# Row stage: where the softmax sums of 14 unit pairs are added up

## The diff under test

The exponentials of pairs 3, 5, 7 and 9 go to a new SBUF tile `ex`, with no sum on the way. Behind the bias of the pair two later, GpSimd adds their columns 137 to 272 onto 0 to 135, and then 69 to 136 onto 0 to 67. VectorE sums the 69 columns left, four pairs later in its order. VectorE alone sums pairs 1 and 11 as before, ScalarE the other eight.

```diff
--- before.py
+++ after.py
@@ -1421,7 +1421,8 @@
     PAIRS = tiles_of_sample()
     NP = len(PAIRS)
     MID = NP // 2
-    BY_VECTOR = (1, 4, 7, 10)
+    BY_VECTOR = (1, 11)
+    BY_POOL = (3, 5, 7, 9)
     LATER = 2
     col = lambda g, t, j: g * 9 + t * 4 + j
 
@@ -1437,6 +1438,9 @@
         nm = m.sb("nm", [128, 2, 27])
         nb = m.sb("nb", [128, 2, 27])
         ps = m.ps("ps", [128, 8, 512])
+        ex = m.sb("ex", [128, 2, len(BY_POOL), 2, N])
+        pool_summed = m.sem("pool_summed")
+        halved = m.sem("halved")
         sums = m.sb("sums", [128, 2, 27])
         zz = [sums[:, s, :] for s in range(2)]
         loaded = [m.sem(f"loaded{s}") for s in range(2)]
@@ -1454,6 +1458,7 @@
         row_max = m.sem("row_max")
         spread = Spread(m, ps, (6, 7), 3)
         sums_gap = m.sb("sums_gap", [128, 1])
+        pool_gap = m.sb("pool_gap", [128, 1])
         with nc.Block() as block:
 
             @block.sync
@@ -1470,6 +1475,7 @@
             def _(pool):
                 pool.memset(qL[:, :, :, :, :], 0.0).then_inc(zeroed, 1)
                 pool.wait_ge(zeroed, 1)
+                pool.memset(pool_gap[:, :], 0.0).then_inc(pool_summed, 2 * len(BY_POOL))
                 pool.wait_ge(mask_set, 2)
                 with pool.Fori(0, B // 2) as it:
                     for s in range(2):
@@ -1479,6 +1485,14 @@
                             pool.wait_ge(maxed, it * (2 * NP) + (n + 1))
                             pool.tensor_tensor(nb[:, s, at], nm[:, s, at], sc[:, ALPHA:ALPHA + 1].to_broadcast([128, len(pair)]),
                                                ALU.mult).then_inc(biased, 1)
+                            if p - 2 in BY_POOL:
+                                k = BY_POOL.index(p - 2)
+                                pool.wait_ge(summed[(n - 2) % 4], it * 7 + ((n - 2) // 4 + 1))
+                                pool.tensor_tensor(ex[:, s, k, :, 0:136], ex[:, s, k, :, 0:136], ex[:, s, k, :, 137:273], ALU.add
+                                                   ).then_inc(halved, 1)
+                                pool.wait_ge(halved, it * (4 * len(BY_POOL)) + (s * len(BY_POOL) + k) * 2 + 1)
+                                pool.tensor_tensor(ex[:, s, k, :, 0:68], ex[:, s, k, :, 0:68], ex[:, s, k, :, 69:137], ALU.add
+                                                   ).then_inc(halved, 1)
                             if (s, p) == (0, 1):
 
                                 ones = C["one"][:, 0:1].to_broadcast([128, PRODUCT_TILES // 16])
@@ -1544,7 +1558,13 @@
                                 v.wait_ge(exp_done, it * (2 * len(BY_VECTOR)) + (s * len(BY_VECTOR) + BY_VECTOR.index(u) + 1))
                                 v.tensor_reduce(zz[s][:, columns(PAIRS[u])], ps[:, bank_u:bank_u + 2, 0:N], AX.X, ALU.add
                                                 ).then_inc(summed[(n - LATER) % 4], 1)
+                            if p - 4 in BY_POOL:
+                                k = BY_POOL.index(p - 4)
+                                v.wait_ge(halved, it * (4 * len(BY_POOL)) + (s * len(BY_POOL) + k) * 2 + 2)
+                                v.tensor_reduce(zz[s][:, columns(PAIRS[p - 4])], ex[:, s, k, :, 0:69], AX.X, ALU.add
+                                                ).then_inc(pool_summed, 1)
                             if p == MID:
+                                v.wait_ge(pool_summed, it * (2 * len(BY_POOL)) + (2 + s) * len(BY_POOL))
 
                                 tail = NP * (1 - s) + BY_VECTOR[-1]
                                 v.wait_ge(summed[tail % 4], it * 7 + (0 if s == 0 else tail // 4 + 1))
@@ -1556,6 +1576,7 @@
                                     v.tensor_copy(C["zsum"][:, bass.ds(it * 54 + 27, 27)], zz[0]).then_inc(zz_kept[0], 1)
                 v.wait_ge(summed[(2 * NP - 1) % 4], B // 2 * 7)
                 v.wait_ge(summed[(NP + BY_VECTOR[-1]) % 4], B // 2 * 7)
+                v.wait_ge(pool_summed, (B + 2) * len(BY_POOL))
                 v.tensor_copy(C["zsum"][:, B * 27:(B + 1) * 27], zz[1])
 
             @block.scalar
@@ -1570,11 +1591,16 @@
                             n = NP * s + p
                             bank = 2 * (n % 4)
                             act.wait_ge(biased, it * (2 * NP) + (n + 1))
+                            if p in BY_POOL:
+                                act.wait_ge(pool_summed, it * (2 * len(BY_POOL)) + (s * len(BY_POOL) + BY_POOL.index(p) + 1))
                             for c, t in enumerate(pair):
                                 i = col(*t)
                                 scores = ps[:, bank + c, 0:N]
                                 if p in BY_VECTOR:
                                     ins = act.activation(scores, scores, ACT.Exp, bias=nb[:, s, i:i + 1], scale=alpha)
+                                elif p in BY_POOL:
+                                    ins = act.activation(ex[:, s, BY_POOL.index(p), c, :], scores, ACT.Exp,
+                                                         bias=nb[:, s, i:i + 1], scale=alpha)
                                 else:
                                     ins = act.activation(scores, scores, ACT.Exp, bias=nb[:, s, i:i + 1], scale=alpha,
                                                          accum_out=zz[s][:, i:i + 1])
```

## What the kernel has to compute

```python
attn = jnp.einsum('bhnd,bhmd->bhnm', fake_quant(q), fake_quant(k))
attn = attn * scale
attn = fake_quant(jax.nn.softmax(attn, axis=-1))
out = jnp.einsum('bhnm,bhmd->bhnd', attn, fake_quant(v))
```

## Baseline

| what | value |
|---|---|
| time, median of 3 runs | 1846.61 us (1846.56 to 1846.76) |
| the profiled execution's own time | 1845.87 us |
| its span | 1844.1 us |
| VectorE's sums (L1545), first and last start | 811.9 and 1205.4 us |
| busy from 937 to 1075 us: PE, DVE, ACT, POOL | 59.09, 128.94, 134.28, 45.55 us of 138 |
| granted TensorE clock there | 0.50 of full speed |
| all exponentials with a sum (L1579) | 608, mean 523 ns |
| all exponentials without one (L1577) | 256, mean 511 ns |
| ScalarE idle ahead of L1579 in the row stage | 15.6 us, of which 14.3 until the bias (L1480) |

### Its profile

One profiled execution on the slowest core, in us unless ns is written; L12 is line 12 of the kernel. 1 busy time (PEld: TensorE's weight loads), 2 busy tenths in 40 slices (PEclk: granted clock), 3 DMA queues, 4 the chain that ended last, 5 costly groups with the idle time before them and its releaser, 6 DMA issues. The chain is left out here.

```text
span 1844.1 us, 35921 instructions
## 1 busy us (share of the span) xinstructions
PE 1400.7 (76%) x10631; PEld 1047.7 (57%) x10631; DVE 1427.6 (77%) x3041; ACT 1264.1 (69%) x3048; POOL 471.2 (26%) x1051
## 2 busy tenths in 40 slices
PE   6999489999997377954444444449999949999977
PEld 5999378888886255721111111125555538888867
DVE  4788557776676487989999999989999947887861
ACT  1776344444443386979999999959999936777752
POOL 6211211111110000223333333326666700010100
PEclk9999789999999688975555555559999969999998
DMA  8877100000000033731011111013333362222210
GB/s 184 242 232 243 45 1 7 11 10 10 10 11 11 20 104 101 261 132 37 27 37 37 34 30 37 27 54 102 100 100 101 89 216 69 67 84 67 69 39 4
DMA packets 88777, 141.13 MB, mean 77 GB/s; under 512 B 12968, under 2 KB 70267, under 8 KB 88577
## 3 DMA queue, kind: packets, MB, share of 16 engines
q1 hardware_dynamic: 84545, 128.36, 24.1%
q0 software_dynamic: 3552, 11.53, 1.9%
q10 hardware_dynamic: 608, 0.31, 0.1%
HBM read 94.36 MB, written 45.80 MB: 76 GB/s over the span
## 5 line engine op out<-in xcount | busy, mean ns | idle before, releaser
L1513 PE MATMUL rw_ps<-rw_qk 32*128 32x273 bf16 x768 | 138.1, 404 | 222.5 <-DVE rw_sums L1545 139.1
L1579 ACT ACTIVATE rw_ps<-rw_ps,rw_nb 128x273 f32<-128x273 f32 x608 | 290.5, 523 | 15.6 <-POOL rw_nb L1480 14.3
L1538 DVE TENSOR_REDUCE rw_nm<-rw_ps 128x2 f32<-128x546 f32 x448 | 292.4, 698 | 11.0 <-PE rw_ps L1513 11.0
L1870 ACT ACTIVATE pr_e<-pr_ps 128x819 f32<-128x819 f32 x288 | 234.0, 854 | 31.1 <-PE pr_ps L1814 22.5
L1513 PEld LDWEIGHTS rw_ps<-rw_qk 32*128 32x128 bf16 x768 | 39.6, 99 | 320.7 <-DVE rw_sums L1545 154.2
L1946 DVE TENSOR_SCALAR pr_p<-pr_e 128x822 bf16<-128x822 f32 x288 | 178.2, 665 | 22.3 <-ACT pr_e L1870 12.8
L1579 ACT ACTIVATION_READ_ACCUMULATOR rw_ps<-rw_ps,rw_nb 128x1 f32 x608 | 163.7, 269 | 0.0
L1814 PE MATMUL pr_ps<-pr_q,raw_tiles 128*128 128x273 bf16 x864 | 151.4, 285 | 12.0 <-DMA pr_q<-kept_QK 11.5
L1480 POOL TENSOR_TENSOR rw_nb<-rw_nm,c_sc 128x2 f32<-128x2 f32 x448 | 86.1, 194 | 268.5 <-DVE rw_nm L1538 268.5
L377 PE MATMUL im_psx<-im_weff,im_xt 120*128 120x193 f32 x784 | 136.9, 334 | 0.7 <-DVE im_bias L400 0.7
L377 PEld LDWEIGHTS im_psx<-im_weff,im_xt 120*128 120x128 f32 x784 | 131.5, 194 | 1.0 <-DVE im_bias L400 1.0
(11 more groups left out here) (407 smaller groups left out, 3579.4 us busy)
## 6 DMA issues: line engine op xcount, KB each, us to landing
im_xt<-in_xcol SPq DMA_DIRECT2D x49, 480.0 KB, 5.7
kept_QK<-qk_qko SPq DMA_DIRECT2D x64, 205.5 KB, 2.0
rw_qk<-kept_QK SPq DMA_DIRECT2D x32, 411.0 KB
raw_tiles<-kept_QK SPq DMA_DIRECT2D x128, 51.4 KB, 1.8
pr_q<-kept_QK SPq DMA_DIRECT2D x32, 205.5 KB, 2.6
qz_yt<-kept_Y SPq DMA_DIRECT2D x32, 204.8 KB
out_hin<-kept_H SPq DMA_DIRECT2D x26, 252.0 KB, 3.2
out<-out_out SPq DMA_DIRECT2D x26, 252.0 KB, 3.1
```

The lines of the kernel that those rows point to most:

```text
L1513: ins = pe.matmul(ps[:, bank + c, 0:N], qk[r, s, 0, g, t * 128:(t + 1) * 128], qk[r, s, 1, g, 0:N], start=True, stop=True)
L1538: v.tensor_reduce(nm[:, s, columns(pair)], ps[:, bank:bank + w, 0:N], AX.X, ALU.max, negate=True).then_inc(maxed, 1)
L1579: ins = act.activation(scores, scores, ACT.Exp, bias=nb[:, s, i:i + 1], scale=alpha, accum_out=zz[s][:, i:i + 1])
L1870: act.activation(e[:, w % 3, :, 0:N], ps[:, 3 * at:3 * at + 3, 0:N], ACT.Exp, scale=alpha).then_inc(exp_done[at], 1)
```

## Measured

Change in run time: +0.59%.

The changed kernel takes 1857.92 us (median of 4 runs, 1853.41 to 1859.58) against 1846.59 us before. The ratio is 1.0059, with a 95% interval of 1.004 to 1.0079: slower by 11 us.

What follows compares the result with a forecast made beforehand. ScalarE was the tightest engine, with GpSimd becoming the pace through pairs 5 to 11. Per sample 0.6 us lost against 0.4 gained, 0.2 x 32 = 6 us slower: 1853 us, 8 chances in 10 between 1836 and 1872.

Steps and rivals of the forecast that it cites:

- a gain of 0.4: Row stage, per sample: four summing exponentials become plain ones, 0.47 to 0.37 us each, saving ScalarE about 0.4 us, 13 us overall.
- 0.6 us lost per sample: GpSimd's queue, pairs 5 to 11: two pairs cost GpSimd 1.84 us against ScalarE's 1.68, plus delays and waits around the additions.
- the price of an addition: GpSimd's two additions per pair, 272 and 136 columns: estimated 0.8 and 0.5 us, from 1.8 to 1.95 us for 768 columns.
- The strongest way to the other side: Additions take 0.65 and 0.4 us, GpSimd keeps ahead of ScalarE, about 1835 us; faster by over 0.2% was given 0.32.
- The late first addition: GpSimd's first addition starts late, as pair 5's bias follows VectorE's sum of pair 1; may delay pair 6's bias some tenths.
- VectorE's waits for the second addition: VectorE's short sums wait for GpSimd's second addition, before the next maximum; no separate size given.

## Review

### Why the prediction came out on the right side for a reason that was only half right

The prediction was 1853 us, from 1836 to 1872, slower; 1857.92 us were measured. The side was luck: with the losses that it named and without the one that it did not, the kernel is faster than before (1841.27 us, 0.9979 of the time before). By the pace of a sample, the plain exponentials gain 0.32 us, the additions cost 0.22 and the place of one of VectorE's sums costs 0.47, together 0.37 us slower; the prediction had a gain of 0.4, a cost of 0.6 and nothing for the place. Point by point:

- The main cause of the slowdown was not in the prediction. The change moves one of the pairs that VectorE sums alone from 10 to 11; that it sums "pairs 1 and 11 as before" holds for the way and not for the pair, as ScalarE summed pair 11 before. Its sum, two pairs later in VectorE's order, then stands after the last maximum of the sample and before the first of the next, and its exponentials are not done: VectorE waits 0.69 us, the next sample's first bias comes late, and ScalarE, the tightest engine, idles 0.47 us at each of 31 boundaries between samples. With the pair put back to 10 and all else kept, the kernel fell from 1.0059 to 0.9979 of the time before (15 us); in the kernel before, moving that pair to 11 alone cost 0.54% (10 us). The prediction priced how many pairs each engine sums, and never which ones.
- The step that failed: "0.6 us lost per sample" in GpSimd's queue, which was to set the pace through pairs 5 to 11. It was set down as the whole loss, 19 us over 32 samples. With each addition cut to one column per unit (0.2 us each, most of the row sums left out), 7.6 us came back, 0.23 us per sample by the pace; with the pair at 10 as well, cutting them saved 0.22. (The measured times give 4 us for the latter, with intervals that allow 1 to 8.) So GpSimd's load was a real cost, but it was put two and a half times too high. GpSimd did not become the pace either: it spent 126.8 us of the stage waiting for maxima ahead of its biases. The loss lies in every second sample, where ScalarE starts pairs 6 and 10 0.22 us late each, the latter only together with VectorE's copy of 0.62 us.
- Behind that lies in part the price of an addition. It was put at 0.8 and 0.5 us from additions of 768 columns in another stage; the trace has 0.665 and 0.424 us. The Trainium skill, in "GPSIMD Engine Reference", section 3.1, gives 4497 ns for 2048 elements of such an addition. An estimate from that page by columns alone is 0.60 and 0.30 us; the trace shows 0.665 and 0.424 us. A line through these two is a fixed 0.18 us and 1.77 ns per column; it gives 0.19 us for an addition of two columns, which took 0.198.
- The strongest way to the other side was named as quick additions, 0.65 and 0.4 us, with most of 13 us won, and 1835 us. The additions were that quick, and the kernel was slower all the same. With the pair at 10 it took 1841.27 us (0.9979), so quick additions alone would have won 4 us and not 13.
- The late first addition was seen rightly: in one sample the exponentials of pair 3 ended at 1003.40 us, and the addition started at 1003.93, behind the bias of pair 5. It did hold back the bias of pair 6 by some tenths, which began at 1005.05 though its maximum had ended at 1004.33. VectorE's waits for the second addition, feared in the prediction, came to 2.7 us in all.
- The gain was nearly right. A plain exponential into SBUF costs ScalarE what one into PSUM costs (114.2 us for 256, 113.6 us before), and VectorE's short sum took 0.29 us against 0.25 reckoned. With the pair at 10 and the additions cut short, the pace fell from 12.426 to 12.105 us per sample, 0.32 of the 0.4 us reckoned, and the measured time by 8 us.

So the part of the change that its words speak of, exponentials to SBUF and halves added by GpSimd, gains 0.2%; the place of one pair, which goes along with it, costs 0.8% and turns the sum.

That VectorE stood before a sum that could not start, with ready scores behind it, is shown by the timeline of the changed kernel: the next sample's scores were there at 1010.41 us and their maximum began at 1011.55. The Trainium skill says in "Perfetto Trace Analysis", section "Tensor Engine Instruction (MATMUL, LD_WEIGHTS)", that VectorE, ScalarE and GpSimd take their queue strictly in order; the trace agrees.

### What to carry to other kernels

When work is dealt out anew among engines that run in order, look at where each piece lands in the order, not only at how much each engine gets: here one sum that stands one pair later, ahead of the next sample's first step, cost 15 us, more than the whole redistribution won. Put work that waits for a later engine where that engine has certainly passed, and keep it away from the last instruction before a boundary that the tightest engine depends on. An idle time and its count name such a place: ScalarE waited 48 times for a bias instead of 17, and the 31 new waits are the 31 boundaries between samples.

### What the runs showed of the hardware that was not expected

In the changed kernel a VectorE copy of 128 x 27 values from SBUF to SBUF took 0.62 us instead of 0.17, in all 16 samples in which GpSimd had begun an addition 0.08 us before it, and it ended 0.04 us after that addition. In the other 16 samples, clear of the additions, it took 0.18 us, and moved to behind pair 4 it took 0.170 us. The Trainium skill, in "SBUF — State Buffer", section "Who interferes with whom", says that a copy by VectorE can take a port pair that it shares with GpSimd, that whoever issues first holds it for a whole instruction, and that on trn2 a `tensor_reduce` never contends. The trace agrees on the copy, which lasted as long as the addition. It agrees on the reduction as far as it goes: of VectorE's maxima over two units, which read PSUM, the 208 beside an addition for over 0.3 us took 0.718 us (median) and the 208 clear of additions 0.719. No reduction out of SBUF overlapped an addition by more than 0.07 us in the changed kernel. The 0.45 us more of the copy cost little: with the copy moved to behind pair 4 the pace fell by 0.07 us per sample, some 2 us in all, which the measured ratio alone (1.0056 after 1.0059) does not tell apart.
